# A four-layer graph network: centre product made in the output pass, layer 2's input recomputed from x1 and z

### What is the reference?

```python
x2 = x1 + batchnorm2(z)                     # layer 1 ends: z = batchnorm1(y) + feed-forward result
h2 = relu(layernorm(x2))
x3 = x2 + attention(h2)                     # layer 2: K, Q, V, a score for each edge, segment sums by target
h3 = relu(layernorm(x3))
msg = (ssp(edge_attr @ W_wv1.T + b_wv1) @ W_wv2.T + b_wv2) * (h3 @ W_v.T)[dst] @ W_wvl.T + b_wvl
out = h3 @ W_c.T + b_c + segment_sum(msg, src)     # layer 3: the centre product and the messages
x4 = x3 + ssp(out) @ W_o.T + b_o            # ssp(v) = softplus(v) - log 2
```

### What does the change do?

The feed-forward stage fills the message sum in DRAM with the centre bias, one more 192 KB store for each half chunk. The add stage drops the store of x2, and the scaling of z moves from ScalarE to VectorE. The second attention reads z and x1 in place of x2, and scales, turns and adds them again; it no longer makes the centre product, and stores h3 transposed in place of it. The output stage reads that transposed h3 as a fourth transfer per chunk, and makes the centre product on TensorE in the same accumulation that turns the message sum.

```diff
@@ feed_forward_spans
+                def start_sum(n, s, turn):
+                    chunk = turn * (SLOTS // 2) + s // 2
+                    sp.dma_start(span_of(accumulator, chunk)[:, s % 2 * THIRD:(s % 2 + 1) * THIRD], start_row[:, :]).then_inc(started, 16)
-                walk(sp, tiles, [(0, load), (5, store)])
+                sp.wait_ge(start_set, 1)
+                walk(sp, tiles, [(0, load), (5, store), (6, start_sum)])
@@ add_spans
-                walk(sp, n_chunks, [(0, load), (3, store), (6, store_normed)])
+                walk(sp, n_chunks, [(0, load), (6, store_normed)])
-                walk(act, n_chunks, [(0, norm), (3, apply), (2, lambda n, s, turn: ln_deviate(ln, nc, act, n, s))])
+                walk(act, n_chunks, [(3, apply), (2, lambda n, s, turn: ln_deviate(ln, nc, act, n, s))])
+                def scale(n, s, turn):
...
+                    nc.vector.tensor_scalar(flat(scaled[:, s % 2, :, :]), flat(zs[:, s, :, :]), k["bn"][:, 2:3], k["bn"][:, 3:4],
+                                            ALU.mult, ALU.add).then_inc(scaled_ready, 1)
-                walk(dve, n_chunks, [(3, lambda n, s, turn: ln_centre(ln, nc, dve, n, s)),
-                                     (1, lambda n, s, turn: ln_sums(ln, nc, dve, n, s)), (0, add),
-                                     (1, lambda n, s, turn: ln_between(ln, nc, dve, n, s)), (0, count),
-                                     (1, lambda n, s, turn: ln_var(ln, nc, dve, n, s))])
+                walk(dve, n_chunks, [(4, lambda n, s, turn: ln_centre(ln, nc, dve, n, s)),
+                                     (2, lambda n, s, turn: ln_sums(ln, nc, dve, n, s)), (1, add),
+                                     (2, lambda n, s, turn: ln_between(ln, nc, dve, n, s)), (0, scale),
+                                     (2, lambda n, s, turn: ln_var(ln, nc, dve, n, s)), (1, count)])
@@ attention2_spans
+        turned = psum("turned", [P, 2, 512])
...
+                def add_base(n, s, turn):
+                    dve.wait_ge(z_turned, n + 1)
+                    dve.wait_ge(loaded[s], (turn + 1) * 16)
...
+                    nc.vector.tensor_tensor(base[:, s % 2, :, :].rearrange("p (b r) d -> p b (r d)", b=2), halves(turned),
+                                            xs[:, s % NODE_SLOTS, :, :].rearrange("p (b r) d -> p b (r d)", b=2), ALU.add).then_inc(base_ready, 1)
-                walk(dve, n_chunks, [(4, lambda n, s, turn: ln_centre(ln, nc, dve, n, s)),
+                walk(dve, n_chunks, [(1, add_base),
+                                     (4, lambda n, s, turn: ln_centre(ln, nc, dve, n, s)),
...
+                def turn_z(n, s, turn):
+                    pe.wait_ge(z_scaled, n + 1)
+                    if reused(n, 6):
+                        pe.wait_ge(copied, n - 5)
+                    for r in range(TILES):
+                        last = nc.tensor.transpose(turned[:, r // 3, r % 3 * D:(r % 3 + 1) * D], scaled[:, s % 2, r, :], k["identity"][:, :])
+                    last.then_inc(z_turned, 1)
+                def turn_normed(n, s, turn):
+                    pe.wait_ge(ln["applied"], n + 1)
+                    pe.wait_ge(base_ready, ahead(n, 5))
...
                 walk(pe, n_chunks, [(0, lambda n, s, turn: edges_turn_src(ed, nc, pe, k, n, s, turn)),
+                                    (1, turn_z),
                                     (2, lambda n, s, turn: edges_sum(ed, nc, pe, n, s)),
                                     (0, lambda n, s, turn: edges_turn_dst(ed, nc, pe, k, n, s)),
-                                    (6, turn_low),
-                                    (7, multiply_low),
-                                    (6, turn_high),
-                                    (0, lambda n, s, turn: edges_project(ed, nc, pe, k, w_kv, w_q, k["bias_rows"], n)),
-                                    (7, multiply_high)])
+                                    (6, turn_normed),
+                                    (0, lambda n, s, turn: edges_project(ed, nc, pe, k, w_kv, w_q, k["bias_rows"], n))])
+                def scale(n, s, turn):
+                    act.wait_ge(z_loaded[s], (turn + 1) * 16)
...
+                    nc.scalar.activation(flat(scaled[:, s % 2, :, :]), flat(zs[:, s % NODE_SLOTS, :, :]), ACT.Identity, bias=k["bn"][:, 3:4],
+                                         scale=k["bn"][:, 2:3]).then_inc(z_scaled, 1)
                 walk(act, n_chunks, [(0, lambda n, s, turn: edges_copy_src(ed, nc, act, n)),
                                      (5, norm_rest),
                                      (5, store_normed),
                                      (0, lambda n, s, turn: edges_copy_dst(ed, nc, act, n)),
-                                     (6, copy_low),
-                                     (7, take_low),
                                      (4, store_new),
-                                     (6, copy_high),
+                                     (6, copy_turned),
                                      (0, lambda n, s, turn: edges_copy_query(ed, nc, act, n)),
-                                     (7, take_high),
-                                     (7, store_made),
+                                     (7, store_turned),
                                      (4, norm),
                                      (0, lambda n, s, turn: edges_score(ed, nc, act, n, s)),
-                                     (3, lambda n, s, turn: ln_deviate(ln, nc, act, n, s))])
+                                     (3, lambda n, s, turn: ln_deviate(ln, nc, act, n, s)),
+                                     (0, scale)])
@@ output_spans
+                    sp.dma_start(normed[:, s, :], column_chunk(normed_T, n)).then_inc(loaded[s], 16)
-                walk(sp, n_chunks, [(0, load), (5, store)])
+                walk(sp, n_chunks, [(0, load), (1, load_x), (6, store)])
-                walk(dve, n_chunks, [(3, add), (1, soften)])
+                walk(dve, n_chunks, [(4, add), (2, soften), (3, bias)])
+                def add_up(n, s, turn):
...
+                    for r in range(TILES):
+                        nc.tensor.matmul(total[s % 2][:, r // 3, r % 3 * D:(r % 3 + 1) * D], acc[:, s, r, :], k["identity"][:, :],
+                                         is_transpose=True, start=r % 3 == 0, stop=False, skip_group_check=True)
+                    for h in range(2):
+                        last = nc.tensor.matmul(total[s % 2][:, h, 0:THIRD], k["W"]["l3_c"], normed[:, s, h * THIRD:(h + 1) * THIRD],
+                                                start=False, stop=True, skip_group_check=True)
+                    last.then_inc(totalled, 1)
-                walk(pe, n_chunks, [(2, multiply), (1, turn_over)])
+                walk(pe, n_chunks, [(3, multiply), (0, add_up)])
-                walk(act, n_chunks, [(2, copy), (0, tails)])
+                walk(act, n_chunks, [(0, size), (0, decay), (0, tail)])
@@ spans
-    feed_forward_spans(nc, k, y_T, z_T, n_chunks, valid)
-    add_spans(nc, k, x1, z_T, x2, h2, n_chunks)
-    attention2_spans(nc, k, h2, x2, x3, h3, sum3, n_chunks)
+    feed_forward_spans(nc, k, y_T, z_T, sum3, n_chunks, valid)
+    add_spans(nc, k, x1, z_T, h2, n_chunks)
+    attention2_spans(nc, k, h2, x1, z_T, x3, h3, h3_T, n_chunks)
-    output_spans(nc, k, x3, sum3, out, n_chunks)
+    output_spans(nc, k, x3, h3_T, sum3, out, n_chunks)
```

More of the change, by code:

```diff
@@ L3062, in _, with feed_forward_spans @@
                 bn_finish_scalar(bn, nc, act)
-def feed_forward_spans(nc, k, y_T, z_T, n_chunks, valid):
+def feed_forward_spans(nc, k, y_T, z_T, accumulator, n_chunks, valid):
     tiles = 2 * n_chunks
@@ L3073, in feed_forward_spans @@
         z = sbuf("z", [P, SLOTS, THIRD])
+        start_row = sbuf("start_row", [P, THIRD])
         up = [psum(f"up{s}", [P, 2, 512]) for s in range(2)]
@@ L3079, in feed_forward_spans @@
             sem(x) for x in ("normed_ready", "raised", "hidden_ready", "lowered", "z_ready", "eps_set"))
+        spread, start_set, started = (sem(x) for x in ("spread", "start_set", "started"))
         bn = bn_state(sbuf, psum, sem, tiles - 1)
@@ L3098, in store @@
                     sp.dma_start(half_of(z_T, s % 2, turn * (SLOTS // 2) + s // 2), z[:, s, :]).then_inc(stored[s], 16)
-                walk(sp, tiles, [(0, load), (5, store)])
+                def start_sum(n, s, turn):
[3 more added lines that the diff above has]
+                walk(sp, tiles, [(0, load), (5, store), (6, start_sum)])
                 for s in range(SLOTS):
                     sp.wait_ge(stored[s], 16 * uses(tiles, s))
+                sp.wait_ge(started, 16 * tiles)
             @block.vector
@@ L3106, in _ @@
                 nc.vector.memset(bn["eps"][:, :], BN_EPS).then_inc(eps_set, 1)
+                dve.wait_ge(spread, 1)
+                nc.vector.tensor_copy(start_row[:, :], down[0][:, 0:THIRD]).then_inc(start_set, 1)
                 def norm(n, s, turn):
@@ L3150, in lower @@
                     last.then_inc(lowered, 1)
```

(165 more changed lines are left out.)

2 lines of the change are left out of this document (1 added, 1 removed).

### Where does the old version spend its time?

One profiled execution on the slowest core, in us unless ns is written; L12 is line 12 of the kernel. 1 busy time (PEld: TensorE's weight loads), 2 busy tenths in 40 slices (PEclk: granted clock), 3 DMA queues, 4 the chain that ended last, 5 costly groups with the idle time before them and its releaser, 6 DMA issues. The chain is left out here.

```text
span 7941.1 us, 132052 instructions
## 1 busy us (share of the span) xinstructions
PE 5798.8 (73%) x32962; PEld 4406.8 (55%) x32962; DVE 5008.3 (63%) x16748; ACT 4164.3 (52%) x9475; POOL 4127.9 (52%) x3964
## 2 busy tenths in 40 slices
PE   0038887886888888899943388888888666666566
PEld 0027766665777777655532266666666444444465
DVE  5865558997666666666666556666666344444487
ACT  4975555665333333344479845555555333333399
POOL 1027777776777777300000077666663688888500
PEclk7569999998999999999955599999999788888799
DMA  5876669997444444344489955555554344444499
GB/s 154 245 218 208 209 198 304 338 338 258 123 132 132 128 132 132 117 150 151 151 322 389 355 159 182 179 175 175 177 175 150 81 72 70 72 71 70 118 360 333
DMA packets 1008215, 1489.32 MB, mean 188 GB/s; under 512 B 211316, under 2 KB 629688, under 8 KB 1007971
## 3 DMA queue, kind: packets, MB, share of 16 engines
q1 hardware_dynamic: 705602, 868.46, 34.2%
q0 software_dynamic: 170464, 259.07, 14.8%
q10 hardware_dynamic: 132048, 360.64, 11.8%
HBM read 840.59 MB, written 645.11 MB: 187 GB/s over the span
## 5 line engine op out<-in xcount | busy, mean ns | idle before, releaser
L611 POOL DMA_INDIRECT f_l_rows<-f_h,f_l_end x2096 | 2015.1, 961 | 2126.9 <-DMA f_l_end<-kept_idx 1326.6
L611 POOL DMA_INDIRECT f_gcn_rows<-f_table,f_gcn_end x1048 | 1054.2, 1006 | 788.2 <-DMA f_gcn_end<-kept_idx 476.7
L2634 PE MATMUL f_gcn_total<-f_gcn_hot,f_gcn_rows 128*128 128x256 f32 (+1 forms) x2096 | 635.7, 447 | 233.6 <-DMA f_gcn_rows<-f_table,f_gcn_end 125.6
L604 POOL DMA_INDIRECT f_sum<-f_l_edges_sums,f_l_edges_target x392 | 627.1, 1600 | 149.8 <-issue 117.7
L2784 PE MATMUL f_l_sums<-f_l_message,f_l_hot 128*128 128x136 f32 x5240 | 655.6, 281 | 3.2 <-issue 3.2
L2784 PEld LDWEIGHTS f_l_sums<-f_l_message,f_l_hot 128*128 128x128 f32 x5240 | 630.6, 192 | 4.2 <-issue 3.9
L2634 PEld LDWEIGHTS f_gcn_total<-f_gcn_hot,f_gcn_rows 128*128 128x128 f32 x2096 | 380.3, 191 | 441.3 <-DVE f_gcn_hot L2373 109.1
L2583 DVE SCALAR_TENSOR_TENSOR f_gcn_y<-f_gcn_product,kept_dis,const_rows 128x128 f32<-128x128 f32 x1572 | 429.2, 342 | 288.0 <-PE f_gcn_product L2646 286.0
L2764 PE MATMUL f_l_kv<-const_matrices,f_l_rows_T 128*128 128x256 f32 x2096 | 551.6, 397 | 2.1 <-ACT f_l_rows_T L2799 2.1
L2807 ACT ACTIVATE f_l_query<-f_l_q 128x512 f32<-128x512 f32 x262 | 156.4, 597 | 746.4 <-PE f_l_q L2769 739.1
L2660 ACT ACTIVATE f_gcn_acc_T<-f_gcn_total 128x768 f32<-128x768 f32 x262 | 212.3, 810 | 616.4 <-PE f_gcn_total L2634 614.7
(11 more groups left out here) (254 smaller groups left out, 14396.8 us busy)
## 6 DMA issues: line engine op xcount, KB each, us to landing
f_gcn_own<-f_table SPq DMA_DIRECT2D x262, 384.0 KB, 4.3
f_table<-f_norm_out SPq DMA_DIRECT2D x131, 384.0 KB
f_table<-f_gcn_result ACTq DMA_DIRECT2D x131, 384.0 KB, 3.0
f_x<-f_gcn_result ACTq DMA_DIRECT2D x131, 384.0 KB, 4.9
f_h<-f_gcn_normed ACTq DMA_DIRECT2D x131, 384.0 KB, 6.1
f_l_own<-f_h SPq DMA_DIRECT2D x131, 384.0 KB, 3.7
f_y<-f_l_y ACTq DMA_DIRECT2D x131, 384.0 KB
f_ffn_ys<-f_y SPq DMA_DIRECT2D x262, 192.0 KB
```

Of the source, the lines that this page charges most:

```text
L604: pool.indirect_dma_start(accumulator, bass.IndirectOffsetOnAxis(ap=st["target"][:, s, lane:lane + 1], axis=0), st["sums"][:, s % 2, lane, ...
L611: pool.indirect_dma_start(rows[:, lane, :], None, table, bass.IndirectOffsetOnAxis(ap=numbers[:, lane:lane + 1], axis=0)).then_inc(done, 16)
L2634: last = nc.tensor.matmul(total[s % 2][:, b, low - b * THIRD:high - b * THIRD], rows[:, s, lane, :], hot[:, s % 2, HOT_AT[lane]:HOT_AT[lan ...
```

### How long did it take before?

| | |
|---|---|
| time, median of 3 (lowest to highest) | 7947.65 us (7943.85 to 7948.64) |
| the profiled execution: its own time, span | 7943.81 us, 7941.1 us |
| busy over the span: PE, DVE, ACT, POOL | 73%, 63%, 52%, 52% |
| feed-forward, 3330 to 4000 us: PE busy, PE clock, DMA | 670.00 of 670, 1.00, 150 GB/s |
| add stage: first to last `f_add_scaled` | 4020.5 to 4542.2 us, 131 of 1.01 us (ScalarE) |
| second attention, 4700 to 6000 us: PE, DVE, ACT busy, PE clock | 1165, 825, 696 of 1300, 1.00 |
| second attention: first to last store of the centre product | 4659.5 to 6174.4 us |
| output stage: first to last `f_l_nodes_soft` | 7500.0 to 7927.7 us |

### What happened to the run time?

Run time went up by 4.0%.

The changed kernel takes 8259.7 us, the median of four executions (8256.89 to 8267.47), beside 7946.9 us for the kernel before: a ratio of 1.0396, 95% interval 1.0383 to 1.0408. It is slower by 313 us. The profiled execution's span is 8255.0 us, with a mean TensorE clock of 0.873.

A forecast was written before the change was run, and what follows sets the result against it. Feed-forward was taken as bound by TensorE, the second attention by TensorE's order in a closed loop, add and output by transfers. Attention +145, add -50, output +125 us, with the feed-forward's tail, gave +220 us: 8165 us, range 8075 to 8270.

The forecast's parts named there:

- The closed loop in the second attention: Second attention: turn of z, ahead of the sums, waits for scaling behind the same chunk's score, which needs dots, query, projection.
- Its size, +145 us: Second attention: a chunk takes 13.1 us, 1.1 more than 12.04, times 131: +145 us.
- the ring: Second attention, query to query: dots, score, scaling, turn of z, sums, target turn, turn of h3, projection: 13.1 us a chunk.
- The ring's terms at full clock: Second attention: 4.1 us to scaling's end, then turn of z 0.9, sums 2.5, target turn 0.5, h3 0.9, projection 4.26.
- one chunk of 12.04 us: Second attention before the change: a chunk takes 12.04 us, query to query, set by TensorE's order.
- The add stage, -50 us forecast: Add stage, transfer-bound: a quarter of the bytes goes, VectorE gains 0.85 us; 3.65 us a chunk in place of 4.03.
- The output stage, +125 us forecast: Output stage, transfer-bound: a fourth transfer, 0.39 MB at 384 GB/s, costs 1.0 us a chunk; engines stay below 4.3 us.
- The feed-forward stage's extra store: Feed-forward stage: stays bound by TensorE, whose 670 us of 670 hide the added store.
- The way to a faster kernel: Second attention: scaling far enough ahead that TensorE never waits gains 235 us, kernel near 7790 us; chance of faster 0.08.
- three added transposes a chunk: Second attention, TensorE: three more transposes' worth of turning added, yet its own work falls by about 1.8 us.

### Why was the prediction right in direction and short in size?

The forecast was 8165 us, in a range of 8075 to 8270 us; 8259.7 us lies in it, near its upper end. The kernel became slower because the new scaling and turning of z close a loop of waits between ScalarE and TensorE in the second attention: a chunk there takes 14.39 us in place of 11.84 us, +334 us in 131 chunks against 313 us lost in all.

- **The closed loop in the second attention: right, and the main cause.** TensorE's list has the turn of z ahead of the segment sums, ScalarE's list has the scaling of z behind the same chunk's score, and the score needs that chunk's projection. Both engines take their lists in order, so the chunks cannot overlap there. In the trace TensorE idles 3.52 us a chunk until the scaling ends. With only the scaling moved ahead of the query's copy, into ScalarE's idle time, and every transfer kept, the kernel took 7722.85 us in place of 8259.7 us: the loop, with the clock that it takes, cost 537 us, more than the whole loss. The Trainium skill, page "PSUM — Partial Sum Buffer", section "Engine vs sequencer instructions", says that ScalarE's queue is strictly first in, first out, and that matmuls start in program order. The trace agrees: the last input of the sums was done 3.7 us before the turn of z began, and yet they started behind it.
- **Its size, +145 us: the step that missed.** The forecast added up the ring, 13.1 us a chunk, with TensorE's durations at full clock; it measured 14.39 us (+334 us in the stage). It left out that TensorE, made to wait in each chunk, also lost its clock. The granted clock averaged 0.64 over the 4.7 us behind the wait and 1.00 after that; over the stage it fell from 1.00 to 0.85. With twelve spare matmuls put into the wait the kernel took 8017.04 us: the clock stayed at 1.00, and the same ring took 12.55 us, 0.55 below the 13.1. So 1.84 us a chunk, 241 us in 131 chunks, is the clock; without it the stage would have lost 0.71 us a chunk, 93 us. The Trainium skill, page "TensorE: Matmul & The Clock Gate", section "HAM oscillation — how this bites in real kernels", describes this for a wait on transfers in each pass of a loop: each pass starts at the lower clock. The trace agrees with its 0.64 behind the wait, though here the wait is for ScalarE.
- **The ring's terms at full clock: too long, which hid part of the miss.** From the query to the scaling's end the forecast put 4.1 us, where its own terms add up to 3.97; it measured 3.87 us. From there to the next query it put 9.06 us; one chunk of the run with spare matmuls took 8.63 us, as a step starts before the one ahead has ended: the sums last 2.48 us, and the next step starts 2.32 us after they do. Against that, the forecast compared with one chunk of 12.04 us, while the 131 chunks before took 11.84 us each, which is 26 us in all.
- **The add stage, -50 us forecast, -91 us measured.** The bound moved from transfers and ScalarE to VectorE, as forecast: it is busy 407 of 420 us, and no engine waits for a transfer in that window, though their share is still 0.98. VectorE's 344 us before are 2.63 us a chunk; with the 0.85 us that the forecast put in for the scaling that makes 3.48 us, not 3.65, and no row shows the rest. The scaling took 0.674 us, and VectorE waited only 9.5 us in the stage for turned tiles: 3.32 us a chunk. The Trainium skill, page "VectorE: DVE Perf Modes", section "The perf-mode tier table", puts a float32 `tensor_scalar` in SBUF a tier above `tensor_tensor`. The trace agrees on the order: for 768 elements the scaling took 0.674 us, the sum of two SBUF tiles (`f_l_new`) 0.958 us.
- **The output stage, +125 us forecast, +83 us measured.** The forecast took 360 GB/s as the ceiling of the first three transfers and added a fourth (its 1.0 us a chunk would be 131 us, not 125); after the change the stage moves 395 GB/s. Before, ScalarE was busy 363 of 370 us and waited for no other engine and no transfer; the change takes a copy off it (300 of 460 us after). After, TensorE is busy 404.76 of 460 us and waits the other 55.2 us for the fourth transfer. So ScalarE held the rate before, and TensorE's added work has a share in the new one beside the transfer; this is read from these numbers, and no run took it apart.
- **The feed-forward stage's extra store: free, as forecast.** The stage kept its 680 us.
- **The way to a faster kernel: real.** The forecast named it, near 7790 us if the scaling ran ahead of TensorE; with that done it was 7722.85 us, 2.75% below the kernel before. The attention gave 199 us of the 235 us forecast, and by the trace it stopped at GpSimd, which is busy or issuing without a break in that run. The total came out lower than forecast because of the add and output stages. The forecast counted three added transposes a chunk; the change adds six, 0.82 us.

The two misses in the add and output stages, 83 us together, offset much of the attention's 189 us. That is luck: the total came nearer than its parts.

### What carries over to other kernels?

When work is added to a software pipeline, follow the new wait through every engine's list: a step that stands last in one list and is needed near the head of another can close a ring, and then the length of the ring sets the price, not the 1 us of the step. Place such a step where its engine already idles. When TensorE is the one that waits, cost what stands behind the wait at the lower clock as well (here 1.84 of 14.39 us), and look at the granted clock just behind the wait rather than at its mean over the stage.

### What did the runs show of the hardware?

With TensorE idle for 3.52 us in each chunk of 14.39 us, its granted clock averaged 0.64 over the 4.7 us of turns and sums behind the wait, most of it at 1.2 GHz. With 2.84 us of matmuls of no use in that wait, and 0.84 us still idle, the clock stayed at 1.00, which is 2.4 GHz. The added work was worth 243 us: 8259.7 us without it, 8017.04 us with it.
